# Graph attention on 8 cores: softmax division and residual for two heads at once, one norm applied at a later place, first row of scores loaded by itself

## The diff under test

Four things. The denominators, reciprocals, products and residual adds of VectorE (`weights`, `combine`, `add_residual`) are done for heads G-2 and G-1 together, at even heads only; the tiles `total`, `den`, `inv` and `o` get a dimension of two, and the last two heads of the kernel are still done one by one. The norm of unit 2 is applied by ScalarE at slots 46, 48, 50 and 52 of unit 3 in place of slots 11, 15, 22 and 30, and its output is stored after the last row of scores has been issued. From unit 1 on, the second row of scores of a unit is issued only when the first has landed. GpSimd waits, ahead of the factors of a unit's norm, until the previous ones have been applied.

```diff
+TWO = 2
...
         y = sb("y", [P, 2, T, KD], fp32)
         y_parts = [sb(f"y_parts{k}", [P, 2, T, PARTS, KD], fp16) for k in range(2)]
         far = [sb(f"far{k}", [P, BANK_TILES, KD], fp32) for k in range(2)]
-        total = [sb(f"total{k}", [P, T, KD], fp32) for k in range(2)]
-        den = sb("den", [P, T, 1], fp32)
-        inv = sb("inv", [P, T, 1], fp32)
-        o = sb("o", [P, T, K], fp32)
+        total = [sb(f"total{k}", [P, TWO, T, KD], fp32) for k in range(2)]
+        den = sb("den", [P, TWO, T], fp32)
+        inv = sb("inv", [P, TWO, T], fp32)
+        o = sb("o", [P, TWO, T, K], fp32)
         stats = sb("stats", [P, T, 6], fp32)
         mv = sb("mv", [P, T, 2], fp32)
         rstd = sb("rstd", [P, T], fp32)
...
         X_SQUARE, X_SUM = [12, 20, 28, 36], [15, 23, 31, 39]
         NORM = [8, 9, 10, 11, 17, 18, 25, 26]
         APPLY = [11, 15, 22, 30]
+        LAST_APPLY = [46, 48, 50, 52]
         MEAN = 11
         FILL = [36, 37, 38, 39, 41, 43, 57, 58]
         SCORE_W, SQUARE_W = 52, 57
...
                 sp.wait_ge(turned_copied, u + 1)
                 sp.dma_start(s_home[u].rearrange("c (t n) -> t c n", t=T), turned_s[:, :]).then_inc(s_stored, 16)
+
+            def row_loads(G):
+
+                return (G - 1) // ROW_BUFS + 1 if G % ROW_BUFS else G // ROW_BUFS
             def load_row(G):
...
                         sp.wait_ge(x_squared, 2 * PAIRS)
                         sp.wait_ge(x_summed, 2 * F)
                         load_x(1)
-                    if u - 1 >= B and h >= H - PAIRS // 2:
-                        store_out(u - 1, PAIR * (h - H + PAIRS // 2))
-                        store_out(u - 1, PAIR * (h - H + PAIRS // 2) + 1)
+                    if h == 1:
+                        sp.wait_ge(rows_in[H * u % ROW_BUFS], 16 * row_loads(H * u))
                     load_row(H * u + h)
+            for k in range(PAIRS):
+                store_out(UNITS - B, k)
             for k in range(PAIRS):
                 store_out(UNITS - 1, k)
...
                 n = PAIRS * u + k
                 tiles = slice(k * PAIR, (k + 1) * PAIR)
+                wait(pool, applied, T * u)
                 pool.wait_ge(normed, 2 * PAIR * (n + 1))
                 nc.gpsimd.tensor_scalar(rstd[:, tiles], mv[:, tiles, 1], EPS, None, ALU.add).then_inc(rstds, 1)
                 nc.gpsimd.tensor_scalar(shift[:, tiles], mv[:, tiles, 0], -1.0, None, ALU.mult).then_inc(rstds, 1)
...
                                 sign_tile(n, t)
                         if it in PART and (h < H - 1 or prep):
                             high_part(G + 1, PART[it])
-                        if ends and job(APPLY, s) is not None:
-                            for t in range(PAIR * job(APPLY, s), PAIR * (job(APPLY, s) + 1)):
+                        k = job(APPLY if prep else LAST_APPLY, s) if ends else None
+                        if k is not None:
+                            for t in range(PAIR * k, PAIR * (k + 1)):
                                 apply_tile(u - 1, t)
                         if s == SPREAD_X:
...
                     return
                 dve.wait_ge(far_read, n + 1)
                 parts = acc[n % ACCS][:, 0:(b - a) * W2].rearrange("p (t k c) -> p t k c", k=2, c=KD)
-                nc.vector.tensor_tensor(total[G % 2][:, a:b, :], parts[:, :, 0, :], far[n % 2][:, 0:b - a, :], ALU.add)\
+                nc.vector.tensor_tensor(total[G // TWO % 2][:, G % TWO, a:b, :], parts[:, :, 0, :], far[n % 2][:, 0:b - a, :], ALU.add)\
                   .then_inc(acc_read, 1)
-            def weights(G, tiles, step):
+            def weights(G, heads, tiles, step):
                 u, h = divmod(G, H)
-                q = graph(u)
-                dve.wait_ge(acc_read, acc_group(G, tiles.stop - 1)[0] + 1)
+                q, pair = graph(u), total[G // TWO % 2]
+                dve.wait_ge(acc_read, acc_group(G + heads.stop - 1 - heads.start, tiles.stop - 1)[0] + 1)
                 dve.wait_ge(bounds, BOUNDS * (u + 1))
-                nc.vector.tensor_scalar(den[:, tiles, :], total[G % 2][:, tiles, K:KD], inv_bound[q][:, 0:1], TINY,
+                nc.vector.tensor_scalar(den[:, heads, tiles], pair[:, heads, tiles, K], inv_bound[q][:, 0:1], TINY,
                                         ALU.mult, ALU.max).then_inc(dens, 1)
                 dve.wait_ge(dens, step + 1)
-                nc.vector.reciprocal(inv[:, tiles, :], den[:, tiles, :]).then_inc(dens, 1)
+                nc.vector.reciprocal(inv[:, heads, tiles], den[:, heads, tiles]).then_inc(dens, 1)
                 if h == 0:
-                    nc.vector.tensor_scalar(empty[q][:, :, :], den[:, :, :], TINY, None, ALU.is_equal).then_inc(empties, 1)
-
-            def combine(G, tiles, step):
-
-                ct = tiles.stop - tiles.start
-                weight_of = inv[:, tiles, :].to_broadcast([P, ct, K])
+                    nc.vector.tensor_scalar(empty[q][:, :, 0], den[:, 0, :], TINY, None, ALU.is_equal).then_inc(empties, 1)
+
+            def combine(G, heads, tiles, step):
+
+                ch, ct = heads.stop - heads.start, tiles.stop - tiles.start
+                weight_of = inv[:, heads, tiles].rearrange("p h (t a) -> p h t a", a=1).to_broadcast([P, ch, ct, K])
+                sums = total[G // TWO % 2][:, heads, tiles, 0:K]
                 dve.wait_ge(dens, step + 2)
                 if layer(G // H) == 0:
-                    nc.vector.scalar_tensor_tensor(o[:, tiles, :], total[G % 2][:, tiles, 0:K], 0.0, weight_of,
+                    nc.vector.scalar_tensor_tensor(o[:, heads, tiles, :], sums, 0.0, weight_of,
                                                    ALU.max, ALU.mult).then_inc(combined, 1)
                 else:
-                    nc.vector.tensor_tensor(o[:, tiles, :], total[G % 2][:, tiles, 0:K], weight_of, ALU.mult)\
-                      .then_inc(combined, 1)
-
-            def add_residual(G):
+                    nc.vector.tensor_tensor(o[:, heads, tiles, :], sums, weight_of, ALU.mult).then_inc(combined, 1)
+
+            def residual_of(G, heads, tiles):
+
+                n = heads.stop - heads.start
+                h = G % H
+                x_h = xs[graph(G // H)][:, tiles, h * K:(h + n) * K].rearrange("p t (h c) -> p h t c", h=n)
+                nc.vector.tensor_tensor(x_h, o[:, heads, tiles, :], x_h, ALU.add).then_inc(residual, 1)
+
+            def add_residual(G, heads, step):
                 u, h = divmod(G, H)
-                x_h, o_h = xs[graph(u)][:, :, h * K:(h + 1) * K], o[:, :, :]
-                dve.wait_ge(combined, G + 1)
-                wait(dve, filled, fills_before(G))
+                dve.wait_ge(combined, step + 1)
+                wait(dve, filled, fills_before(G + heads.stop - 1 - heads.start))
                 if h == 0 and layer(u) == 0:
                     dve.wait_ge(x_in[u], 16 * PAIRS)
-                nc.vector.tensor_tensor(x_h, o_h, x_h, ALU.add).then_inc(residual, 1)
+                residual_of(G, heads, slice(0, T))
+
+            BOTH, FIRST, SECOND = slice(0, TWO), slice(0, 1), slice(1, 2)
+            DONE_LAST = HEADS // TWO
             RESIDUAL_AT, LAST_RESIDUAL_AT = 6, 3
...
                 if t == 0:
                     dve.wait_ge(mean_copied, u + 1)
                     dve.wait_ge(empties, u + 1)
-                wait(dve, residual, heads)
+                wait(dve, residual, heads // TWO)
                 x_t = xs[q][:, t, :]
                 nc.vector.scalar_tensor_tensor(x_t, h_mean[q][:, :], empty[q][:, t, :], x_t, ALU.mult, ALU.add)\
                   .then_inc(filled, 1)
             def norm_stats(u, t):
                 if t == 0:
-                    dve.wait_ge(residual, H * (u + 1))
+                    dve.wait_ge(residual, H // TWO * (u + 1))
                     dve.wait_ge(filled, T * (u + 1))
                 nc.vector.bn_stats(stats[:, t, :], xs[graph(u)][:, t, :]).then_inc(normed, 1)
...
                 G, u = HEADS - 1, UNITS - 1
                 tiles = slice(k * PAIR, (k + 1) * PAIR)
-                weights(G, tiles, step)
-                combine(G, tiles, step)
-                x_h = xs[graph(u)][:, tiles, (H - 1) * K:D]
-                dve.wait_ge(combined, G + k + 1)
+                weights(G, SECOND, tiles, step)
+                combine(G, SECOND, tiles, step)
+                dve.wait_ge(combined, DONE_LAST + k + 1)
                 if k == 0:
-                    dve.wait_ge(residual, G)
+                    dve.wait_ge(residual, DONE_LAST)
                     dve.wait_ge(filled, T * UNITS)
-                nc.vector.tensor_tensor(x_h, o[:, tiles, :], x_h, ALU.add).then_inc(residual, 1)
-                dve.wait_ge(residual, G + k + 1)
+                residual_of(G, SECOND, tiles)
+                dve.wait_ge(residual, DONE_LAST + k + 1)
                 for t in range(tiles.start, tiles.stop):
                     nc.vector.bn_stats(stats[:, t, :], xs[graph(u)][:, t, :]).then_inc(normed, 1)
```

(17 more changed lines are left out.)

## What the kernel has to compute

```python
def gnn(x, A, W_proj, W_att, b_att):           # layer 0
    xp = jnp.einsum('bnd,do->bno', x, W_proj)
    xh = xp.reshape(B, N, H, k).transpose(0, 2, 1, 3)
    a_src = jnp.einsum('bhnk,hk->bhn', xh, W_att[:, :k])
    a_dst = jnp.einsum('bhnk,hk->bhn', xh, W_att[:, k:])
    scores = a_src[:, :, :, None] + a_dst[:, :, None, :] + b_att[None, :, None, None]
    scores = jax.nn.leaky_relu(scores, negative_slope=0.2)
    att = jax.nn.softmax(jnp.where((A > 0)[:, None], scores, -1e30), axis=-1)
    out = jax.nn.relu(jnp.einsum('bhij,bhjk->bhik', att, xh))
    return out.transpose(0, 2, 1, 3).reshape(B, N, H * k)

x = layernorm(x + gnn(x, adj, ...))            # layer 0
x = layernorm(x + gnn(x, adj, ...))            # layer 1, weights and scores of its own
```

## Baseline

| | |
|---|---|
| time, median of 3 runs | 492.31 us (491.89 to 492.45) |
| the profiled execution | 492.19 us, span 490.4 us on its slowest core, core 1 |
| spans of the 8 cores | 482.2 to 490.4 us, granted clock 0.952 to 0.967 |
| TensorE matmul busy | 441.1 us, 90% |
| VectorE busy | 399.1 us, 81%, 829 instructions |
| ScalarE busy | 372.0 us, 76%, 500 instructions |
| GpSimd busy | 176.7 us, 36% |
| chain that ended last | PE 48%, DVE 24%, ACT 10%, issue 9%, DMA 5%, POOL 2% |

### Profiler output for the unedited kernel

One profiled execution on the slowest core, in us unless ns is written; L12 is line 12 of the kernel. 1 busy time (PEld: TensorE's weight loads), 2 busy tenths in 40 slices (PEclk: granted clock), 3 DMA queues, 4 the chain that ended last, 5 costly groups with the idle time before them and its releaser, 6 DMA issues.

```text
span 490.4 us, 20233 instructions; the slowest of 8 cores (482.2 to 490.4 us)
## 1 busy us (share of the span) xinstructions
PE 441.1 (90%) x8956; PEld 409.1 (83%) x8956; DVE 399.1 (81%) x829; ACT 372.0 (76%) x500; POOL 176.7 (36%) x285
## 2 busy tenths in 40 slices
PE   5999979999989987899989999999989999887760
PEld 5777869998979987799978999999988999886760
DVE  0448948866997998687997998787997997989994
ACT  2426986696758997899966988999849969999413
POOL 0006330332045345434422525554324425564213
PEclk9989889999998999899999999999999999989795
DMA  7955994322037221110004111110012212220004
GB/s 204 309 186 121 332 295 164 107 71 85 5 94 216 48 45 45 45 45 3 3 8 131 46 45 45 46 47 3 3 47 101 80 41 94 89 89 4 1 3 172
DMA packets 16599, 43.14 MB, mean 88 GB/s; under 512 B 1920, under 2 KB 4608, under 8 KB 16384
## 3 DMA queue, kind: packets, MB, share of 16 engines
q1 hardware_dynamic: 16224, 41.82, 27.3%
q10 hardware_dynamic: 288, 0.04, 0.0%
HBM read 37.39 MB, written 4.46 MB: 85 GB/s over the span
## 4 chain that ended last, share of the span: by engine, by line
PE 48%; DVE 24%; ACT 10%; issue 9%; DMA 5%; POOL 2%; SPq 0%; ACTq 0%; DVEq 0%; POOLq 0%
PE acc L1136 23%; PE wide L1175 10%; ACT neg L561 5%; PE wide L1161 4%; PE misc L1161 4%; DVE neg L888 3%; DVE xs L975 3%; DMA rows<-s_home 2%; DVE total L922 2%; DVE far L913 2%; PE acc L1175 2%; PE acc L1161 2%; ACT adj_rows L561 1%; PE wide L1233 1%; DMA neg<-in_W0T 1%
## 5 line engine op out<-in xcount | busy, mean ns | idle before, releaser
L561 ACT ACTIVATE neg<-rows,sd 128x1024 fp8e4<-128x1024 f32 x168 | 182.4, 1141 | 14.2 <-DMA rows<-s_home 14.2
L1136 PE MATMUL acc<-y_parts,pos 128*128 128x65 f16 x2816 | 123.6, 196 | 9.9 <-DVE pos L895 6.0
L1136 PE MATMUL acc<-y_parts,neg 128*128 128x65 f16 x2816 | 122.1, 196 | 3.0 <-DVE y_parts L901 3.0
L1136 PEld LDWEIGHTS acc<-y_parts,pos 128*128 128x128 fp8e4 x2816 | 108.9, 100 | 16.4 <-DVE pos L895 6.8
L490 POOL TENSOR_TENSOR y<-h_ones,pvq 128x260 f32<-128x260 f32 x128 | 92.1, 744 | 73.6 <-DVE y_parts L901 58.0
L1136 PEld LDWEIGHTS acc<-y_parts,neg 128*128 128x128 fp8e4 x2816 | 104.9, 99 | 3.6 <-DVE y_parts L901 3.6
L498 POOL TENSOR_TENSOR y_parts<-y,y_parts 128x260 f16<-128x260 f32 x64 | 47.1, 756 | 132.9 <-ACT y_parts L569 132.8
L1136 PEld LDWEIGHTS acc<-y_parts,adj_rows 128*128 128x128 fp8e4 x1792 | 60.6, 98 | 3.2 <-DVE y_parts L901 0.9
L1136 PE MATMUL acc<-y_parts,adj_rows 128*128 128x65 f16 x1792 | 61.8, 194 | 1.2 <-DVE y_parts L901 0.7
L561 ACT ACTIVATE adj_rows<-rows,sd 128x1024 fp8e4<-128x1024 f32 x56 | 61.0, 1142 | 0.0
L1175 PE MATMUL wide<-weight,xT 128*128 128x272 f32 x160 | 45.1, 429 | 4.2 <-issue 3.0
(11 more groups left out here) (140 smaller groups left out, 647.8 us busy)
## 6 DMA issues: line engine op xcount, KB each, us to landing
rows<-s_home SPq DMA_DIRECT2D x31, 512.0 KB, 5.3
adj_rows<-in_adjT SPq DMA_DIRECT2D x12, 512.0 KB, 12.6
xs<-in_x SPq DMA_DIRECT2D x8, 512.0 KB, 8.3
out_x<-xs SPq DMA_DIRECT2D x8, 512.0 KB, 2.8
weight<-in_W SPq DMA_DIRECT2D x4, 512.0 KB, 15.9
xs<-in_adjT SPq DMA_DIRECT2D x4, 512.0 KB, 14.9
xs<-in_xT SPq DMA_DIRECT2D x4, 512.0 KB, 11.3
xT<-in_xT SPq DMA_DIRECT2D x3, 512.0 KB, 9.6
```

The source lines that it names most:

```text
L561: nc.scalar.activation(edge_bufs(G)[0][:, t, :], s_ps[:, :] if G == 0 else rows[G % ROW_BUFS][:, :], ACT.Sign, bias=sd[graph(u)][:, t, H + ...
L1136: last = nc.tensor.matmul(acc[bank % ACCS][:, at:at + KD], edge[:, t, cols], y_parts[G % 2][:, k, t, part], start=(t == 0 and part == 0), ...
```

## Expected

The prediction took TensorE to bound mid-unit, and VectorE, with ScalarE close behind, around unit boundaries and through most of the last unit. Terms 4.5 + 3 + 2 + 3 = 12.5 us gave 480 us, between 474 and 487.

## On the chip

Run time went down by 1.0%.

| | before | after |
|---|---|---|
| time, median of 4 runs each | 492.10 us | 486.24 us (485.42 to 487.80) |
| ratio | | 0.9895, 95% interval 0.9866 to 0.9923 |
| the profiled execution | 492.19 us, span 490.4 us (core 1) | 486.36 us, span 484.4 us (core 1) |
| spans of the 8 cores | 482.2 to 490.4 us | 476.2 to 484.4 us |
| VectorE busy, instructions | 399.1 us, 829 | 390.9 us, 769 |

A forecast was written before the change was run, and what follows sets the result against it.

The forecast's parts named there:

- What a merged pair saves on VectorE: Fixed instruction cost saved by doing two heads together: about 0.75 us a pair, some 11 us of VectorE for 15 pairs.
- What of it comes off the end: Less than half of VectorE's pairing saving falls where VectorE sets the pace, so 4 to 5 us off the kernel time.
- The norm of unit 2 applied late: Last unit: ScalarE's 3.7 us wait for the norm's shift and its eight applications leave the signs' way, 3 us.
- The first row by itself: Starts of units 2 and 3: holding the second row back shortens the first's load, 1 to 2 us twice, 3 in all.
- The slot cleared by the pairing, ahead of the score preparation: Slot 46: a product and an add of 0.7 us each no longer precede score preparation, 1 us each time, 2 in all.
- The other side: Merged product and add hold up TensorE's edges and bank reads, late applications delay the last head's signs: 495 us; slower, chance 0.08.
- its two terms: The pairing's forecast gains: 4.5 us from VectorE's saved work and 2 us from the cleared slot 46.

## Looking back

### Why the direction was right and the size was twice too large

**The main cause.** Pairing the heads relieves VectorE of 11 us, and most of it became idle time of VectorE: with the pairing alone the kernel took 490.30 us against 491.54 (ratio 0.9981, 0.9962 to 0.9999), 1.2 us less. Over the stages from head 0 to head 31 VectorE was busy 10.8 us less. Only the last four heads of units 1 and 2 turned that into time, 2.6 us less work and 3.0 us less length, and 0.6 of it was lost again in the four heads behind the first of them. In the other stages VectorE was idle for longer by what it saved: in the middle of unit 2 TensorE had next to no gap (busy 51.3 of 51.4 us before), and in unit 3, from head 23 to head 31, 2.5 us less work left the length at 87.8 us (87.7 before), because VectorE then waited for signs of ScalarE. The whole change gives 5.9 us by the medians, 5.2 by the ratio (0.9895, 0.9866 to 0.9923). Measured alone, the late norm gives 2.4 us, the pairing 1.2 and the lone row 0.7. The rest, 1.0 to 1.6 us, is within the noise of these times; the traces show where parts help each other, in unit 3, by 1.8 us.

**What a merged pair saves on VectorE (forecast 0.75 us a pair, 11 us in all): right.** The residual add went from 2 x 742 to 1309 ns, the denominator from 2 x 303 to 288, the reciprocal from 2 x 203 to 253. The product, which the prediction took to cost what the add costs, went from 2 x 704 to 1258 ns in layer 0 and from 2 x 778 to 1323 in layer 1. The paired steps take 13.7 us less, the mean of 8 cores; VectorE's instructions together 11.6 less, since its edge instructions on operands that all lie in SBUF became slower by 2.3 us. The Trainium skill, "VectorE: DVE Perf Modes", in its section on the TRN2 errata, states (N + 151) / 0.96 ns for an fp32 `tensor_tensor`. That gives an estimate of 691 ns for 512 elements and 1224 for 1024, so 157 ns saved by a merge. The trace agrees for the adds that nothing held up: 26 of the 31 single ones took 691 to 694 ns, 11 of the 15 merged ones 1224 to 1227. The means of 742 and 1309 come from the others, 5 single and 4 merged ones, which took about 0.3 us more, each beside a GpSimd instruction (two of the quick ones ran beside one too).

**What of it comes off the end (forecast 4.5 us): this step failed.** The forecast said that a microsecond saved on VectorE around the unit boundaries and through most of the last unit is worth most of a microsecond. It took VectorE to set the pace wherever it was over 90% busy. Two kinds of stretches were counted in that do not pay. At the end of unit 0 VectorE was idle for only 4.2 of 54.9 us, and yet 2.0 us less work shortened nothing (55.0 us). The granted clock was not what hid it: at 0.97 these heads took 54.5 us before and 54.6 with the pairing. In unit 3 it was busy 70.5 of 76.2 us; what it saved there shortened nothing, and its waits for signs rose from 4.6 to 7.3 us on the slowest core. A share of 93% leaves 7% in waits, and these were the waits that grew. Only where its idle time was under 2.5 us in 54 did the saving come through.

**Why unit 3 hid it.** ScalarE takes its instructions in program order. The applications of the norm of unit 2 stood between the signs, and three of the four pairs of them waited for GpSimd's shift, which waits for VectorE's statistics. Making nearly all signs a fifth shorter helped in part: heads 23 to 31 became 1.8 us shorter, and the pairing took 0.5 us more off them in place of nothing, while ScalarE stood 6.9 us in front of these applications in place of 3.7. Taking the applications out of the way did more: the late norm alone shortened heads 23 to 31 by 2.7 us, late norm and pairing together by 4.4, the pairing alone by nothing. The Trainium skill, "PSUM — Partial Sum Buffer", section "Engine vs sequencer instructions", calls the queues of ScalarE, VectorE and GpSimd strict FIFO. The trace agrees: ScalarE stood still for 3.7 us in front of three applications while VectorE waited 4.6 us for signs that come behind them. The late norm moves the waits and 6.5 us of application work (8 x 0.81 us) alike; which of the two counts for more was not measured. That work counts too is seen from the shorter signs.

**The norm of unit 2 applied late (forecast 3 us, since ScalarE's waits and applications leave the signs' way): right.** Alone it took 2.4 us off (0.9956, 0.9940 to 0.9973), and what became shorter is unit 3, heads 24 to 31 by 2.6 us.

**The first row by itself (forecast 3 us for two boundaries): four times too large.** ScalarE does wait less, but the load itself shrank by less than was counted. The forecast set the 5.9 us of one core against 3.4 us, which was the shortest of the 31 row loads of that core. As means of 8 cores the first row landed in 4.8 us before and in 4.2 by itself. In the whole change ScalarE's wait on core 1 went from 7.0 to 4.4 us at the boundary into unit 3, of which 0.9 us comes from scores stored sooner; the row landed in 4.3 us there. Alone, this part was worth 0.7 us in all (0.9987, 0.9973 to 1.0000). The second step that failed was to take the length of a link in the chain for its worth. The next-longest path, TensorE with projections and head products that it had anyway, took over after a gain of 1.7 us at the boundary into unit 3, and that gain was shared with the pairing. With the wait for these rows taken away entirely the kernel took 486.02 us against 486.24: the boundary stages became 0.6 and 0.9 us shorter, the stages behind them 0.6 and 1.2 us longer, and TensorE was busy 89.4 of 90 us.

**The slot cleared by the pairing, ahead of the score preparation (forecast 2 us on top): not there.** The scores are indeed stored 0.9 us sooner at both boundaries, counted from the first read of the fourth head before it, with the pairing alone as with the whole change. But the product and the add are only moved to a later slot, and the pairing alone gave 1.2 us where its two terms had 6.5.

**The other side (merged instructions hold up TensorE, 495 us): no.** The pairing alone lengthened heads 16 to 20 by 0.6 us, with TensorE full in both kernels (51.3 of 51.4 us, 51.9 of 52.0), so nothing was held up there; what had come sooner waited. In unit 3 its saving went into waits for signs. With the late norm in place the merged instructions did not hold TensorE up: it was idle for 7.6 us of heads 24 to 31 with single heads and for 6.8 with pairs. The late norm did not delay the last head's signs either: VectorE has no wait for signs left from 395 to 460 us.

### What to carry to other kernels

- An engine that is 93% busy is not yet the one that sets the pace. Look at what its last 7% wait for: if that is another engine's output, work taken from it adds to this wait. Here 10.8 us less work gave 1.2 us.
- The length of a DMA in the chain is an upper bound. What it is worth to shorten it is the distance to the next path, and that is read from the engine that takes over behind it: if it is full for the next 80 us, only the gap right before it can be won. And a length is read on all cores: 5.9 us on one was 4.8 in the mean of eight.
- An instruction that nobody needs soon, but that waits for somebody, is best put behind all that others wait for in the same in-order program. That was the cheapest part of this change, 2.4 us without one instruction less, and in unit 3 it made another part pay.
- Stages that are cut at instants must hold the same work in both kernels. Cut at an even head, the pairing seemed to make unit 3 1.1 us longer; cut at an odd one, where all kernels owe the same, it left it at 87.8 us.

### What the runs showed that was not expected

- Of VectorE's 132 edge instructions with all operands in SBUF, on core 1 of the kernel before, 74 had no GpSimd instruction beside them and took 680 ns in the mean, at most 694; 30 ran beside GpSimd's `y<-h_ones,pvq` and took 915, up to 1145; the other 28, beside other GpSimd instructions, took 760. The 125 with one operand in PSUM took 676 to 682 ns either way. In the kernel after, 37 and not 30 ran beside `y<-h_ones,pvq`, at 951 ns, and the sum of all went from 99.1 to 101.4 us. GpSimd itself was busy 181.0 us in place of 176.7.
- A sign instruction of ScalarE took 1140 ns for 1024 columns and 926 for 768: a quarter fewer columns saved a fifth of its time.
- A row loaded by itself, 512 KB, landed in 4.2 us behind the store of the scores (mean of 8 cores and two boundaries) and in 3.4 us in the quietest stretch of the kernel before.
- Heads 4 to 8 took 54.5 to 54.7 us on cores with a granted clock of 0.97 or 1.00 there and 55.1 to 55.6 on those at 0.94, in the kernel before, with the pairing alone, with the late norm alone and after the change. Heads 24 to 31 of the kernel before took 76.2 to 76.4 us at 0.91 as at 0.96.
